# A six-layer transformer tile: exponential ahead of both squares, logarithms grouped, sum of p ahead of the rotary parts

## The chip, the cores and the metric

The kernel runs on one core of one Trainium2 chip. The metric is the device time of one execution in microseconds (us). Three runs of the kernel before gave 2998.84, 2998.87 and 3002.41 us, so the median is 2998.87 us. The execution that was profiled took 2999.85 us, 1 us over that median.

The engines are named as the profile names them: PE (TensorE matmuls; its weight loads are listed as PEld), DVE (VectorE), ACT (ScalarE), POOL (GpSimd) and SP (SyncE, which issues the DMAs here). Each engine takes its instructions in the order written; semaphores make one engine wait for another.

## The reference

The input x is 32 sequences of 64 tokens with 128 features. Four blocks of cross attention and expert layers come first; they are not touched here. The last block, which the change touches, is a transformer of six layers. One layer computes

```python
qkv = shift_tokens(x) @ Wqkv                 # 16 heads of 64
q, k = l2norm(q) * q_scale, l2norm(k) * k_scale
q = q * cos * scale + rotate_half(q) * sin * scale      # k likewise, with 1 / scale
sim = where(mask, -max, 8 * q @ k.T)         # windows of 32 tokens and the window before
x = (softmax(sim) @ v) @ Wo + x
xn = (x' - mean) / sqrt(var + 1e-5) * g + b             # x' = shift_tokens(x)
a, gate = split(xn @ W1 + b1)
x = a * gelu(gate) @ W2 + b2 + x
```

Two places need an inverse square root: the norms of q and k, and the deviation of the layer norm. ACT computes both as exp(-0.5 * ln(.)).

## The kernel before

The transformer is `local_transformer`. Its 2048 tokens are cut into 16 *units* of two sequences (128 tokens) for the attention and 4 *groups* of four units (512 tokens) for the feed-forward part; with six layers there are 96 units and 24 groups. All engines run through the same list of *steps*, one for each unit `n`, written out in full by `steps`; `r = n % 4` and `g = n // 4` say where in its group a step stands. In step n an engine works on several units at once: unit n's scores, softmax and values, unit n-1's weighing of values, unit n+1's turned q and k, unit n+2's projections, squares and rotary parts, and one piece of the feed-forward part of an earlier group. The period of the work is therefore four steps, r = 0, 1, 2, 3.

PE's order in a step (L1132 to L1290) is: scores of unit n into psD (first instruction L1124, which adds the mask); q and k of unit n+2 into psA and psB (L1116); values of unit n into psD (L1132); weighing of unit n-1 into psC (helper, L481); turning the scaled q of unit n+1 through psA (L1159); a feed-forward piece; turning p of unit n (L1166); turning k of unit n+1 (L1159 again, psB); a last feed-forward piece or the output projection (L1177). The feed-forward piece in the middle is `hidden` (L1205) of m=2 at r=0, `centre_x` (L1185) and `outputs` (L1213) at r=1, `hidden` of m=0 at r=2. At r=3 `hidden` of m=1 stands at the end.

Three waits in that list matter. `turn(n+1, 0)` overwrites psA, so it waits until DVE has read the projected q of unit n+2 out of psA, in `rotary_parts(n+2, 0)` (L1425 and L1428, called *the parts of q* below; semaphore parts_ready); `turn(n+1, 1)` waits in the same way for the parts of k in psB. `turn_p` waits for POOL to scale p by the inverse sums (L1300). `hidden` waits for `copy_out` on ACT (L1331), because both use psC.

On ACT a step holds: the square of the projected q (L1318, psA), the exponential of unit n's p (L1378), the square of k (psB), [r=2: `shift_and_scale` L1370], copies of v, of the weighed values and of turned q (L1386, L1331, L1324), [a gelu or the layer norm's square], copies of turned p and k (L1400, L1324), then `norm` (logarithm L1337, exponential L1340), [r=1: `deviation`, L1360 and L1363], [r=3: a gelu]. The parts of q on DVE wait for the square of q. Wherever the next function needs another table, an ACT_TABLE_LOAD is put ahead of it, with the line of the instruction it serves.

On DVE a step holds: row maximum (L1471), subtraction (L1474), [r=2: `normalise` L1466, xn = xc * rstd; r=0: a gate], the parts of q, the sum of p (L1485) and its reciprocal (L1487), the parts of k, the sums of squares (L1434, L1437), and additions. On POOL: laying out x (L1292), p times the inverse sum (L1300), the sums of the rotary parts (L1278), then, once the norms are there, q and k times the inverse norms (L1284, two instructions).

Of the kernel before, what the change touches and what calls it, by code (L numbers as in the profile page):

```python
# [73 lines left out]
class Kernel:  # L74
# [12 lines left out]
    def sig(self, name):  # L87
        return self.signals[name]
# [925 lines left out]
def local_transformer(k, out):  # L1014
# [11 lines left out]
    with ExitStack() as ctx:  # L1026
# [25 lines left out]
        def is_unit(n):  # L1052
            return 0 <= n < UNITS

        def is_group(g):
            return 0 <= g < GROUPS
# [18 lines left out]
        with nc.Block() as block:  # L1075
# [238 lines left out]
            def _(act):  # L1314
# [19 lines left out]
                def norm(n):  # L1334
                    act.wait_ge(*sig("norms_clamped").got(n + 1))
                    act.wait_ge(*sig("qk_scaled").got(2 * n))
                    nc.scalar.activation(norms[:], norm_max[:], ACT.Ln, scale=NORM_UP).then_inc(  # L1337
                        sig("norms_logged").sem, 1)
                    act.wait_ge(*sig("norms_logged").got(n + 1))
                    nc.scalar.activation(norms[:], norms[:], ACT.Exp, scale=-0.5).then_inc(sig("norms_ready").sem, 1)  # L1340
# [16 lines left out]
                def deviation(g):  # L1357
                    act.wait_ge(*sig("var_ready").got(g + 1))
                    act.wait_ge(*sig("xc_scaled").got(g))
                    nc.scalar.activation(rstd[:], psC[:, GRP:2 * GRP], ACT.Ln, bias=k.eps[:, 0:1]).then_inc(  # L1360
                        sig("rstd_logged").sem, 1)
                    act.wait_ge(*sig("rstd_logged").got(g + 1))
                    nc.scalar.activation(rstd[:], rstd[:], ACT.Exp, scale=-0.5).then_inc(sig("rstd_ready").sem, 1)  # L1363
# [9 lines left out]
                def step(n, r, g):  # L1373
                    if is_unit(n + 2):
                        square(n + 2, 0)
# [3 lines left out]
                    if is_unit(n + 2):  # L1379
                        square(n + 2, 1)  # L1380
# [22 lines left out]
                    if is_unit(n + 2):  # L1403
                        norm(n + 2)
                    if r == 1 and is_group(g - 1):
                        deviation(g - 1)
                    if r == 3 and is_group(g - 1):
                        gelu(g - 1, 1)

                steps(step)  # L1410

            @block.vector
            def _(dve):
# [54 lines left out]
                def step(n, r, g):  # L1468
# [11 lines left out]
                    if is_unit(n + 2):  # L1480
                        rotary_parts(n + 2, 0)
# [6 lines left out]
                    if is_unit(n + 2):  # L1488
                        rotary_parts(n + 2, 1)
                        sum_norms(n + 2)  # L1490
# [621 lines left out]
```

## Time and profile before

| what | value |
|---|---|
| median of three runs | 2998.87 us (2998.84 to 3002.41) |
| the profiled execution | 2999.85 us, its span 2998.0 us |
| mean granted TensorE clock | 0.929 of full speed |
| PE busy | 2537.5 us (85%) |
| DVE busy | 1879.2 us (63%) |
| ACT busy | 1783.4 us (59%) |
| POOL busy | 1032.6 us (34%) |
| first step of the transformer (n=0) | at 1326.12 us |
| ACT table loads ahead of L1360 and L1363 | 24 each, 1283 ns each |

The busy shares are means over very different blocks; the transformer is a little over the last half of the span. There the four-step pattern repeats to a hundredth of a microsecond, so one group of four steps can be read in place of all. The granted clock is given as a share of the full 2.4 GHz: 1.00 is full, 0.50 is 1.2 GHz, and a stretch that holds both lies between.

### The profile page before, as it was taken

The numbers are of one execution on the slowest core, as the hardware profiler recorded it, in microseconds if no ns is written. First come the engines' busy times: TensorE is split into PE (matmuls) and PEld (weight loads), VectorE is DVE, ScalarE is ACT, GpSimd is POOL, SyncE is SP. The second block draws the span as 40 slices with busy tenths as digits, with TensorE's granted clock in tenths as the row PEclk, the third lists the DMA queues.
The fourth block names the chain that finished last, engine by engine and source line by source line (L and its number), as shares of the span: only waits on it lengthen the run. The fifth ranks groups of instructions, "written<-read, shape, count | busy, mean of one in ns | idle before, by whom it ended". The sixth has DMA issues, their size and how long they took to land.

```text
span 2998.0 us, 62576 instructions
## 1 busy us (share of the span) xinstructions
PE 2537.5 (85%) x25648; PEld 1714.4 (57%) x25648; DVE 1879.2 (63%) x2616; ACT 1783.4 (59%) x2161; POOL 1032.6 (34%) x625
## 2 busy tenths in 40 slices
PE   1899979986776997658899898999989989899986
PEld 1788856754555554435555555555555555555553
DVE  5899831125585334357777777677677777777772
ACT  1555533332333112347887888887888778887883
POOL 0000000000000000037566666666656656666650
PEclk8999989987887998769999999999999999999998
DMA  5000020002000000000000000000000000000000
GB/s 179 1 0 0 1 65 1 0 0 66 1 1 0 1 0 0 0 15 2 2 2 31 9 2 2 31 9 2 31 9 2 2 31 8 2 2 2 2 5 11
DMA packets 34028, 39.35 MB, mean 13 GB/s; under 512 B 7932, under 2 KB 28944, under 8 KB 32784
## 3 DMA queue, kind: packets, MB, share of 16 engines
q1 hardware_dynamic: 33088, 36.10, 3.9%
q8 instruction: 164, 2.69, 0.4%
q14 instruction: 56, 0.46, 0.1%
q10 hardware_dynamic: 720, 0.10, 0.0%
HBM read 35.15 MB, written 1.05 MB: 12 GB/s over the span
## 4 chain that ended last, share of the span: by engine, by line
issue 30%; POOL 21%; PE 4%; ACT 1%; DVE 1%; POOLq 0%; ACTq 0%
POOL lt_rotated L1278 14%; POOL lt_scaled L1284 6%; PE lt_psC L1205 1%; POOL lt_xs L1292 1%; PE lt_psC L1177 1%; PE lt_psC L1213 0%; PE lt_psD L1132 0%; POOL lt_p L1300 0%; PE lt_psA L1116 0%; PE lt_psD L1166 0%; ACT lt_oT L1331 0%; PE lt_psD L467 0%; PE lt_psC L481 0%; ACT lt_squares L1318 0%; POOLq L1283 0%
## 5 line engine op out<-in xcount | busy, mean ns | idle before, releaser
L1278 POOL TENSOR_TENSOR lt_rotated<-lt_straight,lt_crossed 128x1024 f32<-128x1024 f32 x192 | 450.1, 2367 | 7.5 <-DVE lt_crossed L1428 7.4
L1284 POOL TENSOR_TENSOR lt_scaled<-lt_rotated,lt_norms 128x1024 f32<-128x1024 f32 x192 | 361.2, 1903 | 261.8 <-ACT lt_norms L1340 261.8
L1300 POOL TENSOR_TENSOR lt_p<-lt_p,lt_rsum 128x1024 f32<-128x1024 f32 x96 | 182.8, 1904 | 361.7 <-DVE lt_rsum L1487 361.7
L1471 DVE TENSOR_REDUCE lt_rmax<-lt_psD 128x16 f32<-128x1024 f32 x96 | 117.6, 1225 | 173.4 <-PE lt_psD L467 173.4
L1434 DVE TENSOR_REDUCE lt_norm_sums<-lt_squares 128x32 f32<-128x2048 f32 x96 | 218.5, 2276 | 0.0
L605 POOL COPY na_kv_u<-ctxT_sb 128x512 f32 (+1 forms) x8 | 4.9, 616 | 602.5 <-SPq L596 557.2
L1205 PE MATMUL lt_psC<-lt_xn,lt_w 128*128 128x512 f32 (+1 forms) x288 | 168.0, 713 | 52.1 <-ACT lt_oT L1331 39.8
L1713 ACT ACTIVATE hT<-psH,w_l_b 128x512 f32<-128x512 f32 x160 | 109.6, 687 | 167.5 <-PE psH L1678 166.7
L1732 DVE SCALAR_TENSOR_TENSOR x_rows<-psY,route_weights,x_rows 128x128 f32 (+1 forms) x256 | 72.1, 344 | 214.4 <-PE psY L1688 213.8
L1116 PE MATMUL lt_psA<-bank,lt_xs 128*128 128x512 f32 x384 | 193.8, 628 | 4.6 <-POOL lt_xs L1292 3.3
L1132 PE MATMUL lt_psD<-bank,lt_xs 128*128 128x512 f32 x384 | 182.4, 598 | 5.2 <-DVE lt_p L1474 5.2
L1116 PE MATMUL lt_psB<-bank,lt_xs 128*128 128x512 f32 x384 | 181.3, 594 | 0.4 <-issue 0.4
L1318 ACT ACTIVATE lt_squares<-lt_psA 128x1024 f32<-128x1024 f32 x96 | 97.9, 1019 | 137.8 <-PE lt_psA L1116 137.8
L1177 PE MATMUL lt_psC<-lt_oT,bank 128*128 128x256 f32 x768 | 173.8, 379 | 0.9 <-ACT lt_gl L1346 0.9
L1400 ACT COPY lt_pT<-lt_psD 128x1024 f32<-128x1024 f32 x96 | 97.7, 1017 | 105.6 <-PE lt_psD L1166 105.4
L1159 PE MATMUL lt_psA<-ident_sb,lt_scaled 128*128 128x128 f32 x768 | 110.2, 289 | 58.5 <-DVE lt_crossed L1428 58.3
L1177 PEld LDWEIGHTS lt_psC<-lt_oT,bank 128*128 128x128 f32 x768 | 142.2, 190 | 19.7 <-issue 2.4
L481 PEld LDWEIGHTS lt_psC<-lt_pT,lt_v 64*64 64x64 f32 x6144 | 99.1, 135 | 75.7 <-issue 75.7
L1166 PEld LDWEIGHTS lt_psD<-ident_sb,lt_p 128*128 128x128 f32 x768 | 92.3, 146 | 87.2 <-issue 87.2
L1425 DVE TENSOR_TENSOR lt_straight<-lt_psA,lt_tables 128x1024 f32<-128x1024 f32 x96 | 117.6, 1225 | 37.9 <-ACT lt_squares L1318 37.7
L1166 PE MATMUL lt_psD<-ident_sb,lt_p 128*128 128x128 f32 x768 | 105.6, 283 | 41.1 <-POOL lt_p L1300 41.1
L275 PE MATMUL l_psA<-l_feats,l_spread 128*128 128x128 f32 x1024 | 120.8, 280 | 21.8 <-ACT l_feats L441 21.7
(287 smaller groups left out, 5880.2 us busy)
## 6 DMA issues: line engine op xcount, KB each, us to landing
bank<-in_L_Wqkv SPq DMA_DIRECT2D x6, 1536.0 KB, 8.3
l_bj<-in_boxes_row SPq DMA_DIRECT2D x1, 4096.0 KB, 12.0
bank<-in_L_Wo SPq DMA_DIRECT2D x6, 512.0 KB, 10.2
bank<-in_L_ffn_w SPq DMA_DIRECT2D x1, 2048.0 KB
lt_w<-in_L_W SPq DMA_DIRECT2D x6, 341.0 KB
w_l_W<-in_L_ffn_W SPq DMA_DIRECT2D x3, 512.0 KB, 6.1
ctxT_sb<-in_ctxT SPq DMA_DIRECT2D x1, 1024.0 KB, 9.0
w_l_w<-in_L_ffn_W SPq DMA_DIRECT2D x2, 512.0 KB
```

Of the source, the lines that this page charges most:

```text
L275: last = nc.tensor.matmul(psA[:, h * P:(h + 1) * P], spread[:, c, 2 * h:2 * h + 2, :], feats[:, c, :], start=(c == 0), stop=(c == 3))
L1116: last = nc.tensor.matmul(ps[:, c * GRP:(c + 1) * GRP], seen_by(n), wqkv[l % 2][:, at:at + GRP], start=True, stop=True)
L1132: last = nc.tensor.matmul(psD[:, c * GRP:(c + 1) * GRP], seen_by(n), wqkv[layer_of(n) % 2][:, at:at + GRP], start=True, stop=True)
L1166: last = nc.tensor.transpose(psD[:, h * P:(h + 1) * P], p[:, h * P:(h + 1) * P], ident[:])
L1177: last = nc.tensor.matmul(psC[:, GRP:GRP + 2 * P], wo[g // NG % 2][:, h, :], oT[pair % 2][:, h, :], start=(h == 0), stop=(h == HP - 1))
L1205: last = nc.tensor.matmul(psC[0:rows, which * GRP:(which + 1) * GRP], w1[l % 2][:, at:at + rows], xn[:], start=True, stop=True)
L1278: nc.gpsimd.tensor_tensor(rotated[:, which, :], straight[:, which, :], crossed[:, which, :], ALU.add).then_inc(sig("qk_rotated").sem, 1)
L1284: nc.gpsimd.tensor_tensor(v3(scaled[:, which, :], H), v3(rotated[:, which, :], H), cols(norms[:, which * H:(which + 1) * H]), ALU.mult).th ...
L1300: nc.gpsimd.tensor_tensor(v3(p[:], H), v3(p[:], H), cols(rsum[:]), ALU.mult).then_inc(sig("p_ready").sem, 1)
L1425: nc.vector.tensor_tensor(v3(straight[:, which, :], H), rows, table(0, 0, DH), ALU.mult)
L1434: nc.vector.tensor_reduce(norm_sums[:, :, 0], squares[:].rearrange("p w (h e) -> p (w h) e", h=H), AX.X, ALU.add).then_inc(sig("norms_summ ...
L1471: nc.vector.tensor_reduce(rmax[:], v3(psD[:], H), AX.X, ALU.max).then_inc(sig("max_ready").sem, 1)
```

## The change

PE, POOL and SP keep their instructions in the same order. Three things move on ACT and DVE:

- ACT: the exponential of p now stands ahead of both squares (before: between them).
- ACT: `norm` and `deviation` are each split in two. At r=1 the two logarithms stand together, then the two exponentials.
- DVE: the sum of p and its reciprocal stand ahead of the parts of q and the parts of k (before: between them).

```diff
@@ -1331,11 +1331,13 @@
                     nc.scalar.copy(dst, psC[:].rearrange("p (b h i) -> p b h i", b=SPT, h=HP)).then_inc(
                         sig("oT_ready").sem, 1)
 
-                def norm(n):
+                def log_norms(n):
                     act.wait_ge(*sig("norms_clamped").got(n + 1))
                     act.wait_ge(*sig("qk_scaled").got(2 * n))
                     nc.scalar.activation(norms[:], norm_max[:], ACT.Ln, scale=NORM_UP).then_inc(
                         sig("norms_logged").sem, 1)
+
+                def root_norms(n):
                     act.wait_ge(*sig("norms_logged").got(n + 1))
                     nc.scalar.activation(norms[:], norms[:], ACT.Exp, scale=-0.5).then_inc(sig("norms_ready").sem, 1)
 
@@ -1354,11 +1356,13 @@
                     nc.scalar.activation(xsq[:], psC[:, GRP:2 * GRP], ACT.Square)
                     nc.scalar.copy(xc[:], psC[:, GRP:2 * GRP]).then_inc(sig("xc_ready").sem, 1)
 
-                def deviation(g):
+                def log_variance(g):
                     act.wait_ge(*sig("var_ready").got(g + 1))
                     act.wait_ge(*sig("xc_scaled").got(g))
                     nc.scalar.activation(rstd[:], psC[:, GRP:2 * GRP], ACT.Ln, bias=k.eps[:, 0:1]).then_inc(
                         sig("rstd_logged").sem, 1)
+
+                def root_variance(g):
                     act.wait_ge(*sig("rstd_logged").got(g + 1))
                     nc.scalar.activation(rstd[:], rstd[:], ACT.Exp, scale=-0.5).then_inc(sig("rstd_ready").sem, 1)
 
@@ -1371,12 +1375,11 @@
                                          scale=vecs[l % 2][:, 2 * FT:2 * FT + 1]).then_inc(sig("xn_ready").sem, 1)
 
                 def step(n, r, g):
-                    if is_unit(n + 2):
-                        square(n + 2, 0)
                     if is_unit(n):
                         act.wait_ge(*sig("p_shifted").got(n + 1))
                         nc.scalar.activation(p[:], p[:], ACT.Exp, scale=scale).then_inc(sig("p_exp").sem, 1)
                     if is_unit(n + 2):
+                        square(n + 2, 0)
                         square(n + 2, 1)
                     if r == 2 and is_group(g - 1):
                         shift_and_scale(g - 1)
@@ -1401,9 +1404,13 @@
                     if is_unit(n + 1):
                         copy_turned(n + 1, 1)
                     if is_unit(n + 2):
-                        norm(n + 2)
+                        log_norms(n + 2)
                     if r == 1 and is_group(g - 1):
-                        deviation(g - 1)
+                        log_variance(g - 1)
+                    if is_unit(n + 2):
+                        root_norms(n + 2)
+                    if r == 1 and is_group(g - 1):
+                        root_variance(g - 1)
                     if r == 3 and is_group(g - 1):
                         gelu(g - 1, 1)
 
@@ -1477,8 +1484,6 @@
                         normalise(g - 1)
                     if r == 0 and is_group(g - 2):
                         gate(g - 2, 1)
-                    if is_unit(n + 2):
-                        rotary_parts(n + 2, 0)
                     if is_unit(n):
                         dve.wait_ge(*sig("p_exp").got(n + 1))
                         dve.wait_ge(*sig("p_ready").got(n))
@@ -1486,6 +1491,7 @@
                         dve.wait_ge(*sig("sum_ready").got(n + 1))
                         nc.vector.reciprocal(rsum[:], rsum[:]).then_inc(sig("inv_ready").sem, 1)
                     if is_unit(n + 2):
+                        rotary_parts(n + 2, 0)
                         rotary_parts(n + 2, 1)
                         sum_norms(n + 2)
                     if r == 0 and is_group(g - 2):
```

The first place is the end of an r=1 step and the start of an r=2 step on ACT. lt_norms are the norms of q and k, lt_rstd is the deviation, lt_p the probabilities, lt_squares the squares. Before:

```order
L1337 ACT_TABLE_LOAD
L1337 ACTIVATE lt_norms<-lt_norm_max 128x32
L1340 ACT_TABLE_LOAD
L1340 ACTIVATE lt_norms<-lt_norms 128x32
L1360 ACT_TABLE_LOAD
L1360 ACTIVATE lt_rstd<-lt_psC,eps_sb 128x512
L1363 ACT_TABLE_LOAD
L1363 ACTIVATE lt_rstd<-lt_rstd 128x512
L1318 ACTIVATE lt_squares<-lt_psA 128x1024
L1378 ACTIVATE lt_p<-lt_p 128x1024
```

And now:

```order
L1337 ACT_TABLE_LOAD
L1337 ACTIVATE lt_norms<-lt_norm_max 128x32
L1362 ACTIVATE lt_rstd<-lt_psC,eps_sb 128x512
L1342 ACT_TABLE_LOAD
L1342 ACTIVATE lt_norms<-lt_norms 128x32
L1367 ACTIVATE lt_rstd<-lt_rstd 128x512
L1380 ACTIVATE lt_p<-lt_p 128x1024
L1318 ACTIVATE lt_squares<-lt_psA 128x1024
```

Two table loads are gone, the logarithm of the deviation stands ahead of the exponential of the norms, and the exponential of p ahead of the square of psA.

The second place is DVE in the same r=2 step: maximum, subtraction, the layer norm's product lt_xn, then the parts (lt_straight, lt_crossed) of q from psA and of k from psB. Before:

```order
L1471 TENSOR_REDUCE lt_rmax<-lt_psD 128x16
L1474 TENSOR_TENSOR lt_p<-lt_psD,lt_rmax 128x1024
L1466 TENSOR_TENSOR lt_xn<-lt_xc,lt_rstd 128x512
L1425 TENSOR_TENSOR lt_straight<-lt_psA,lt_tables 128x1024
L1428 TENSOR_TENSOR lt_crossed<-lt_psA,lt_tables 128x16x32 x2
L1485 TENSOR_REDUCE lt_rsum<-lt_p 128x16
L1487 RECIPROCAL lt_rsum<-lt_rsum 128x16
L1425 TENSOR_TENSOR lt_straight<-lt_psB,lt_tables 128x1024
L1428 TENSOR_TENSOR lt_crossed<-lt_psB,lt_tables 128x16x32 x2
```

And now:

```order
L1478 TENSOR_REDUCE lt_rmax<-lt_psD 128x16
L1481 TENSOR_TENSOR lt_p<-lt_psD,lt_rmax 128x1024
L1473 TENSOR_TENSOR lt_xn<-lt_xc,lt_rstd 128x512
L1490 TENSOR_REDUCE lt_rsum<-lt_p 128x16
L1492 RECIPROCAL lt_rsum<-lt_rsum 128x16
L1432 TENSOR_TENSOR lt_straight<-lt_psA,lt_tables 128x1024
L1435 TENSOR_TENSOR lt_crossed<-lt_psA,lt_tables 128x16x32 x2
L1432 TENSOR_TENSOR lt_straight<-lt_psB,lt_tables 128x1024
L1435 TENSOR_TENSOR lt_crossed<-lt_psB,lt_tables 128x16x32 x2
```

The sum and the reciprocal have moved ahead of the two lines of psA; the parts of q and of k follow each other.

The third place is ACT from the gelu at the end of an r=3 step into the r=0 step. Before:

```order
L1346 ACT_TABLE_LOAD
L1346 ACTIVATE lt_gl<-lt_psC,lt_vecs 128x512
L1318 ACTIVATE lt_squares<-lt_psA 128x1024
L1378 ACT_TABLE_LOAD
L1378 ACTIVATE lt_p<-lt_p 128x1024
L1318 ACTIVATE lt_squares<-lt_psB 128x1024
```

And now:

```order
L1348 ACT_TABLE_LOAD
L1348 ACTIVATE lt_gl<-lt_psC,lt_vecs 128x512
L1380 ACT_TABLE_LOAD
L1380 ACTIVATE lt_p<-lt_p 128x1024
L1318 ACTIVATE lt_squares<-lt_psA 128x1024
L1318 ACTIVATE lt_squares<-lt_psB 128x1024
```

The number of table loads there is the same; the load and the exponential have moved ahead of the square of psA.

## Rows read from the trace of the kernel before

**Rows 1.** Stretches, one per step, r=0 to 3: length, busy (instructions) per engine, clock, DMA.

```profile
1657.64:1675.31 17.67, 16.17 (x187) 10.57 (x186) 12.38 (x14) 17.49 (x20) 11.55 (x7) 1.00 0.01 3
1675.31:1691.17 15.86, 15.46 (x177) 8.72 (x176) 13.06 (x16) 9.81 (x13) 10.55 (x6) 1.00 0.12 32
1691.17:1710.52 19.35, 16.19 (x186) 10.72 (x187) 12.28 (x14) 19.13 (x22) 10.56 (x6) 1.00 0.02 4
1710.52:1724.68 14.16, 12.65 (x172) 7.68 (x171) 11.78 (x14) 9.15 (x11) 9.54 (x6) 1.00 0.01 1
```

**Rows 2.** Stretches: the r=2 step of the three groups after that; columns as in rows 1.

```profile
1758.20:1778.55 20.35, 17.68 (x187) 11.46 (x188) 12.28 (x14) 19.14 (x22) 10.54 (x6) 0.92 0.00 1
1826.23:1846.69 20.46, 17.70 (x187) 11.41 (x188) 12.62 (x15) 19.12 (x22) 10.56 (x6) 0.92 0.01 2
1894.37:1916.57 22.20, 19.18 (x187) 12.43 (x188) 12.38 (x14) 19.26 (x22) 10.54 (x6) 0.85 0.01 1
```

**Rows 3.** Timeline, r=0 step: start us, us, engine, line, op, out<-in, count [idle before].

```profile
1661.57 0.69 ACT L1346 ACTIVATE lt_gl<-lt_psC,lt_vecs 128x512 f32<-128x512 f32 x1
...
1663.19 1.28 ACT L1378 ACT_TABLE_LOAD   x1
...
1664.49 1.06 ACT L1378 ACTIVATE lt_p<-lt_p 128x1024 f32<-128x1024 f32 x1
...
1664.60 1.16 PE L481 MATMUL lt_psC<-lt_pT,lt_v 64*64 64x64 f32 x64
...
1665.58 1.22 DVE L1485 TENSOR_REDUCE lt_rsum<-lt_p 128x16 f32<-128x1024 f32 x1
...
1665.77 1.06 PE L1159 MATMUL lt_psA<-ident_sb,lt_scaled 128*128 128x128 f32 x8
...
1667.00 1.16 DVE L1425 TENSOR_TENSOR lt_straight<-lt_psB,lt_tables 128x1024 f32<-128x1024 f32 x1
...
1668.08 1.27 DVE L1428 TENSOR_TENSOR lt_crossed<-lt_psB,lt_tables 128x512 f32<-128x512 f32 x2
...
1668.33 1.95 PE L1205 MATMUL lt_psC<-lt_xn,lt_w 128*85 128x512 f32 x4 [1.49 <-ACT lt_oT L1331]
```

**Rows 4.** Timeline, r=1 step, DVE and PE.

```profile
1678.32 1.22 DVE L1474 TENSOR_TENSOR lt_p<-lt_psD,lt_rmax 128x1024 f32<-128x1024 f32 x1
...
1682.28 1.16 PE L481 MATMUL lt_psC<-lt_pT,lt_v 64*64 64x64 f32 x64
...
1683.37 1.09 PE L1159 MATMUL lt_psA<-ident_sb,lt_scaled 128*128 128x128 f32 x8
```

**Rows 5.** Timeline, r=2 step, ACT, POOL, DVE and PE.

```profile
1693.97 0.23 ACT L1340 ACTIVATE lt_norms<-lt_norms 128x32 f32<-128x32 f32 x1
...
1694.28 3.76 POOL L1284 TENSOR_TENSOR lt_scaled<-lt_rotated,lt_norms 128x1024 f32<-128x1024 f32 x2 [3.80 <-ACT lt_norms L1340]
...
1697.51 0.63 ACT L1363 ACTIVATE lt_rstd<-lt_rstd 128x512 f32<-128x512 f32 x1
...
1698.17 0.69 DVE L1466 TENSOR_TENSOR lt_xn<-lt_xc,lt_rstd 128x512 f32<-128x512 f32 x1 [2.75 <-ACT lt_rstd L1363]
...
1701.65 1.06 PE L1159 MATMUL lt_psA<-ident_sb,lt_scaled 128*128 128x128 f32 x8 [2.34 <-DVE lt_crossed L1428]
...
1703.53 1.95 PE L1205 MATMUL lt_psC<-lt_xn,lt_w 128*128 128x512 f32 x4 [0.82 <-issue]
```

**Rows 6.** Timeline, r=3 step, DVE's subtraction and PE turning k.

```profile
1713.54 1.23 DVE L1474 TENSOR_TENSOR lt_p<-lt_psD,lt_rmax 128x1024 f32<-128x1024 f32 x1
...
1722.08 1.04 PE L1159 MATMUL lt_psB<-ident_sb,lt_scaled 128*128 128x128 f32 x8
```

**Rows 7.** Timeline of the first block, a POOL copy twice, once beside a DVE multiply.

```profile
106.83 0.30 POOL L256 COPY l_ctx_u<-ctxT_sb 128x128 f32 x1 [21.04 <-PE l_psB L298]
...
360.80 1.22 DVE L403 TENSOR_TENSOR l_p<-l_p,l_rsum 128x1024 f32<-128x1024 f32 x1
...
361.09 1.09 POOL L256 COPY l_ctx_u<-ctxT_sb 128x128 f32<-128x128 f32 x1 [18.63 <-PE l_psB L298]
```

## Prediction

> **What bounds the kernel now.** I read the table of stretches first, one stretch per step of a group. The four steps take 17.67, 15.86, 19.35 and 14.16 us, 67.04 together [rows 1]; PE is busy for all but 1.50, 0.40, 3.16 and 1.51 of that (length less busy), more than any other engine except ACT at r=0 and r=2, where ACT works 17.49 and 19.13 us. So PE sets the pace, and what can be gained is the time in which it waits; what delays one of its waits is lost.
>
> Then I compared groups. The same r=2 step takes 20.35, 20.46 and 22.20 us in the three groups that follow, with the same DVE and ACT work but a granted clock of 0.92, 0.92 and 0.85 [rows 2]: for part of the step PE runs at 1.2 in place of 2.4 GHz. From the means, low time is (1 - 0.92) x 2 x 20.35 = 3.3 us twice and 0.30 x 22.20 = 6.7 us once. Against 19.35 us that costs 1.00, 1.11 and 2.85 us, on the mean of four groups 1.24, so a group takes 68.28 us. What precedes it is PE's longest pause in a group: 2.34 us ahead of turning q and 0.82 more ahead of the hidden matmuls [rows 5]. At r=0 a pause of 1.49 us [rows 3] comes with a full clock [rows 1].
>
> Last I read the timeline of single steps for what ends PE's waits. At r=2 it is ACT: with two roots of two loads each it reaches the squares late, DVE's parts of q wait for them, and turning q waits for the parts.
>
> **Step r=0: the sum now holds turning q up.** ACT's order from the gelu on was square of q, load, exponential; now load, exponential, square. The gelu ends at 1662.26, load to exponential is 1664.49 - 1663.19 = 1.30, so the exponential runs from 1663.57 to 1664.63 [rows 3]. DVE's sum follows at 1664.67. From the sum to the next parts is 1667.00 - 1665.58 = 1.42, and such parts take 1668.08 + 1.27 - 1667.00 = 2.35 [rows 3], so the parts of q end at 1668.44 and turning q starts, with the 0.13 us that other hand-overs here take, at 1668.57 in place of 1665.77. PE ended its weighing at 1665.76 [rows 3] and now pauses for 2.8 us. The hidden matmuls, which before waited for ACT's copy until 1668.33, follow some 1.0 us after turning q began, at 1669.55: **+1.2 us**. ACT's own chain is as long as before, as the same instructions are only exchanged. p is ready a microsecond earlier, which helps nobody: turning p stands behind the hidden matmuls.
>
> **Step r=1.** The subtraction ends at 1679.54 [rows 4]; exponential 1.05 us, sum, reciprocal and parts of q (1.42 + 2.35) with three hand-overs end at 1684.47, turning q starts at 1684.6 in place of 1683.37, where PE had no pause (weighing ended at 1683.44 by its modelled end) [rows 4]. Some 0.2 us of wait ahead of centring x goes, so **+1.0 us**. ACT is not late: its two squares are exchanged with an exponential that could start 0.25 us earlier.
>
> **Step r=3.** By the same sum from 1713.54 [rows 6] the parts of q end at 1719.7 and the parts of k 2.33 later, at 1722.0; turning k starts at 1722.08 today [rows 6]. PE's pause ahead of turning p moves ahead of turning q: **0**, at most +0.1.
>
> **Step r=2: the gain.** Two loads of 1.30 us go, so the deviation's root ends at 1698.14 - 2.60 = 1695.54, or 4.37 us into the step that begins at 1691.17 [rows 5]. The norms' root comes later by the deviation's logarithm, about 0.70 (the 512-column gelu takes 0.69 [rows 3]): POOL starts scaling at 1694.28 + 0.70 = 1694.98 [rows 5], two instructions of 1.88, ending at 1696.86 and 1698.74.
>
> Now `normalise`, at the head of DVE's queue behind the subtraction, is ready at 1695.6, in the middle of POOL's first scaling; before it started at 1698.17, after both [rows 5]. What that costs is shown from the other side only: a POOL copy of 0.30 us took 1.09 us when a DVE multiply of two SBUF tensors ran across it, and ended 0.16 us behind that multiply [rows 7]. `normalise` also reads two SBUF tensors (xc and rstd). The bounds are no wait at all and a wait for both scalings; I take the middle, a wait for the first one, since normalise asks before the second starts.
>
> The Trainium skill (SBUF — State Buffer, Who interferes with whom) says that a VectorE instruction with two SBUF inputs and a GpSimd instruction that reads SBUF exclude each other, whichever comes second standing still until the first is through. The trace agrees for POOL as the second (the 1.09 us); no row shows DVE as the second.
>
> With that wait normalise ends near 1697.5, and the sum, which stands behind it, starts then; parts of q end 1.42 + 2.35 later at 1701.3, turning q starts at 1701.4 (1701.65 before) and the hidden matmuls a microsecond later at 1702.4 in place of 1703.53 [rows 5]: **-1.1 us**. Without any wait the sum starts behind the exponential at 1696.6, and the hidden matmuls at 1701.45: -2.05. Behind both scalings normalise ends at 1699.4 and it is +0.7.
>
> **The sum.** At a full clock: 1.2 + 1.0 + 0 - 1.1 = +1.1 us a group. The clock: the 2.8 us pause at r=0 is longer than the 2.34 us after which the clock fell in three groups of four, so I let it fall there as often; at r=2 the pause shrinks to about 2.1 us without the second one, and I let it stay up. A fall costs more at r=0. Behind turning q PE now works through to the end of the step, so low time costs its half: 1.7 us for 3.3 and 3.4 for 6.7, on the mean (1.7 + 1.7 + 3.4) / 4 = 1.7 against 1.24 today: +0.46. Together +1.56 us a group. Of the 24 groups the first and the last lack some of these pieces, which leaves 22: +34 us. The unchanged first blocks, and the steps without feed-forward work (bounded as r=3), count as nothing. On the profiled execution's 2999.85 us that gives **3034 us**; the median of the runs is 1 us lower.
>
> The Trainium skill (ScalarE: Activation LUTs, What ACT_TABLE_LOAD costs) puts a switch of tables at about 2.66 us, load and drain together. The trace has 1.30 us from a load to the next exponential. By the page two loads fewer would be 5.3 us, but the exponential of p would still wait for the subtraction, and the sum would be the same.
>
> **Rivals.**
> - *No wait of normalise, clock as above.* For it: no row shows DVE held by POOL. r=2 gains 2.05, so +0.15 at a full clock and +0.61 with falls: 22 x 0.61 = +13, **3013 us**. 22%.
> - *normalise behind both scalings.* POOL's two instructions run as one stretch of 3.76 us today [rows 5], and nothing shows that DVE would get in between. Then r=2 loses 0.7 and PE pauses for 4 us there as well as 2.8 at r=0: +2.9 at a full clock, and falls in both steps of each group at 1.7 to 3.4 each, less 1.24. With 1.7 for each that is +5.1 a group: **3112 us**. 12%.
> - *The clock stays up (the other side).* One mechanism: today's falls come with a second pause 1.1 us behind the first; a single pause, even of 2.8 us, may leave PE's clock at 2.4 GHz, as 1.49 us does. Then the 1.24 us of a group come back. With a free normalise 0.15 - 1.24 = -1.09 a group, -24 us: **2976 us**. It turns faster where falls cost under 1.09 a group, that is under one short fall in two groups. Against it: the pause at r=0 is longer than the first one today. 15%.
> - *The delayed parts of q hold nobody*, because turning q has slack that I did not see: then r=0 and r=1 cost nothing and r=2 gains 1.1, the falls stay: about -20 us, **2980 us**. The wait is written in `turn`, so 4%.
> - *It does nothing that can be told*: gains and losses of 1 to 2 us a group cancel: **3000 us**. 7%.
>
> **How the numbers follow.** My forecast has 40%. Runs of this kernel differ by up to 0.12%, so a difference below 0.2% (6 us) can't be told from none. Faster takes the two cases near 2978 less a little, with a thin tail of the others: 18%. Same takes the cancelling case and the lower part of the free normalise: 13%. Slower is the rest, 69%. The range holds the forecast, the free normalise and most of the clock's case at the lower end; it leaves out the dearest one: 2974 to 3080 us. The forecast alone spans 3015 (falls as cheap as today, r=2 at -1.5) to 3070 (a long fall in nearly every group).
>
> **What will show it.** In the timeline of the changed kernel: at r=0 turning q 11 us into the step behind a pause of some 2.8 us that DVE's lt_crossed ends; at r=1 and r=3 a pause of about 1.2 us at the same place; at r=2 no load between L1337's logarithm and the deviation's, and lt_xn of DVE taking about 1.9 us in place of 0.69 (free: 0.69 near 4.4 us into the step; behind both: 3.8). In the stretches: half-clock time in the r=0 steps rather than at r=2, and four steps of about 18.9, 16.9, 18.2 and 14.2 us where the clock is full. I am wrong if turning q at r=0 starts right behind the weighing, if lt_xn keeps its 0.69 us, or if the granted clock of the transformer rises to 1.00.

## The result and the profile after

| what | before | after |
|---|---|---|
| median | 2998.87 us (2998.49 to 3002.41, five runs) | 3018.19 us (3017.37 to 3019.36, five runs) |
| ratio, with its 95% interval | | 1.0061 [1.0046, 1.0076] |
| span of the profiled execution | 2998.0 us | 3017.6 us |
| mean granted clock | 0.929 | 0.932 |
| DVE, ACT busy | 1879.2, 1783.4 us | 1907.8, 1718.1 us |
| mean of groups 2 to 21 | 68.27 us | 69.31 us |

The kernel became slower, by 19 us. The forecast was 3034 us for the profiled execution, which took 3019.36, so it lay 15 us too high. ACT works 65 us less, most of it the table loads that are gone (48 of 1.28 us are 62 us), and the end still comes later: ACT is not what sets it.

The first view is the table of stretches, one line for each step of a group whose clock stays full (r=0 to 3): length, then busy time and instructions of PE, PEld, DVE, ACT and POOL, the granted clock, and DMA. These lines answer [rows 1].

```profile
1659.07:1677.79 18.72, 15.94 (x187) 10.58 (x186) 12.34 (x14) 17.13 (x20) 10.61 (x6) 1.00 0.01 3
1677.79:1694.47 16.68, 15.24 (x177) 8.69 (x176) 13.07 (x16) 9.95 (x13) 10.59 (x6) 1.00 0.11 30
1694.47:1712.26 17.79, 15.95 (x186) 10.70 (x187) 13.39 (x14) 16.13 (x20) 10.97 (x6) 1.00 0.02 5
1712.26:1726.49 14.23, 12.68 (x171) 7.68 (x170) 11.78 (x14) 9.44 (x11) 10.60 (x6) 1.00 0.00 1
```

PE's work is the same to 0.3 us a step; its idle time moved. r=0 and r=1 lose 1.05 and 0.82 us against [rows 1], r=2 gains 1.56, r=3 loses 0.07: together +0.38. Most groups are not like this one. The same view of the r=0 step of the four groups that follow:

```profile
1726.49:1746.85 20.36, 17.58 (x188) 11.63 (x186) 12.43 (x14) 17.56 (x20) 10.58 (x6) 0.92 0.00 1
1795.55:1817.20 21.65, 18.87 (x187) 12.24 (x186) 12.43 (x14) 17.55 (x20) 10.58 (x6) 0.84 0.00 1
1866.71:1886.93 20.22, 17.44 (x187) 11.64 (x186) 12.43 (x14) 17.55 (x20) 10.60 (x6) 0.92 0.01 2
1935.63:1954.36 18.73, 15.95 (x188) 10.58 (x187) 12.34 (x14) 17.14 (x20) 10.61 (x6) 1.00 0.01 2
```

In [rows 2] the clock fell at r=2; now it falls (part of the step runs at 1.2 GHz) at r=0 in 15 of the groups 2 to 21, and such a fall adds 1.4 to 3.0 us to the 18.72. So one group can't be read in place of all, in either kernel: before, r=0, 1 and 3 repeat to 0.01 us, but r=2 takes 19.35 us in five of these groups and 20.3 to 22.2 in the others, and repeats only after four groups. Groups are therefore compared by their means. The timeline of the r=0 step at full clock (start, duration, engine, line, instruction, count, idle time before it and what ended it) shows the pause:

```profile
1664.96 1.06 ACT L1380 ACTIVATE lt_p<-lt_p 128x1024 f32<-128x1024 f32 x1
...
1666.05 1.22 DVE L1490 TENSOR_REDUCE lt_rsum<-lt_p 128x16 f32<-128x1024 f32 x1 [1.62 <-ACT lt_p L1380]
...
1668.55 1.28 DVE L1435 TENSOR_TENSOR lt_crossed<-lt_psA,lt_tables 128x512 f32<-128x512 f32 x2
...
1669.97 1.06 PE L1159 MATMUL lt_psA<-ident_sb,lt_scaled 128*128 128x128 f32 x8 [2.78 <-DVE lt_crossed L1435]
...
1670.87 1.88 PE L1205 MATMUL lt_psC<-lt_xn,lt_w 128*85 128x512 f32 x4
```

In [rows 3] turning q ran without a pause 8.13 us into the step, since DVE had done the parts of q while ACT did the exponential. Now DVE stands idle for 1.62 us until the exponential is done, sums, then makes the parts, and PE pauses for 2.78 us. The hidden matmuls start 11.80 us into the step in place of 10.69.

At r=2 the timeline of the same group answers [rows 5]:

```profile
1695.73 0.23 ACT L1337 ACTIVATE lt_norms<-lt_norm_max 128x32 f32<-128x32 f32 x1
1695.87 0.67 ACT L1362 ACTIVATE lt_rstd<-lt_psC,eps_sb 128x512 f32<-128x512 f32 x1
1696.56 1.28 ACT L1342 ACT_TABLE_LOAD   x1
1697.85 0.23 ACT L1342 ACTIVATE lt_norms<-lt_norms 128x32 f32<-128x32 f32 x1
1697.98 0.61 ACT L1367 ACTIVATE lt_rstd<-lt_rstd 128x512 f32<-128x512 f32 x1
1698.16 4.21 POOL L1284 TENSOR_TENSOR lt_scaled<-lt_rotated,lt_norms 128x1024 f32<-128x1024 f32 x2 [6.46 <-ACT lt_norms L1342]
...
1698.64 1.97 DVE L1473 TENSOR_TENSOR lt_xn<-lt_xc,lt_rstd 128x512 f32<-128x512 f32 x1
...
1700.53 1.21 DVE L1490 TENSOR_REDUCE lt_rsum<-lt_p 128x16 f32<-128x1024 f32 x1
...
1704.44 1.06 PE L1159 MATMUL lt_psA<-ident_sb,lt_scaled 128*128 128x128 f32 x8 [1.83 <-DVE lt_crossed L1435]
...
1705.34 1.88 PE L1205 MATMUL lt_psC<-lt_xn,lt_w 128*128 128x512 f32 x4
```

No load stands between the two logarithms. DVE's lt_xn lies across POOL's two scalings, and each pays: 1.97 us in place of 0.69, and 4.21 in place of 3.76 [rows 5]. Turning q still waits, 1.83 us in place of 2.34.

### The profile page after: what moved, and what is told of

It is laid out like the page before. It is cut to its first block, busy times and chain, and to the rows that moved or that the text cites. A ratio compares the mean times of both kernels' runs of the same rounds, so it can differ in the third digit from the quotient of the medians.

```text
span 3017.6 us, 62530 instructions
## 1 busy us (share of the span) xinstructions
PE 2524.4 (84%) x25648; PEld 1718.1 (57%) x25648; DVE 1907.8 (63%) x2616; ACT 1718.1 (57%) x2115; POOL 1046.9 (35%) x625
## 3 DMA queue, kind: packets, MB, share of 16 engines
HBM read 35.15 MB, written 1.05 MB: 12 GB/s over the span
## 4 chain that ended last, share of the span: by engine, by line
PE 22%; DVE 15%; issue 10%; ACT 9%; ACTq 0%; POOL 0%; POOLq 0%; DVEq 0%
PE lt_psC L1177 6%; DVE lt_crossed L1435 5%; DVE lt_rsum L1490 4%; PE lt_psC L1205 4%; PE lt_psA L1159 3%; ACT lt_p L1380 3%; PE lt_psB L1159 2%; DVE lt_rmax L1478 2%; DVE lt_p L1481 2%; PE lt_psC L1213 2%; PE lt_psD L467 2%; PE lt_psD L1166 2%; ACT L1337 2%; DVE lt_straight L1432 1%; ACT L1342 1%
## 5 line engine op out<-in xcount | busy, mean ns | idle before, releaser
L1284 POOL TENSOR_TENSOR lt_scaled<-lt_rotated,lt_norms 128x1024 f32<-128x1024 f32 x192 | 371.6, 1956 | 455.4 <-ACT lt_norms L1342 455.4
L1159 PE MATMUL lt_psA<-ident_sb,lt_scaled 128*128 128x128 f32 x768 | 117.1, 302 | 168.0 <-DVE lt_crossed L1435 168.0
L1159 PEld LDWEIGHTS lt_psA<-ident_sb,lt_scaled 128*128 128x128 f32 x768 | 93.9, 155 | 179.7 <-issue 179.6
L1380 ACT ACTIVATE lt_p<-lt_p 128x1024 f32<-128x1024 f32 x96 | 101.4, 1057 | 164.4 <-DVE lt_p L1481 164.1
L1324 ACT COPY lt_qT<-lt_psA 128x1024 f32<-128x1024 f32 x96 | 97.5, 1016 | 142.6 <-PE lt_psA L1159 142.6
L1490 DVE TENSOR_REDUCE lt_rsum<-lt_p 128x16 f32<-128x1024 f32 x96 | 116.8, 1217 | 91.7 <-ACT lt_p L1380 91.7
L1205 PE MATMUL lt_psC<-lt_xn,lt_w 128*128 128x512 f32 (+1 forms) x288 | 160.9, 687 | 9.9 <-ACT lt_xn L1374 4.3
L176 PE MATMUL ln_psT<-ident_sb,ln_sq 128*128 128x128 f32 x128 | 28.6, 416 | 131.0 <-DVE ln_sq L146 131.0
```

Of the source, the lines that this page charges most:

```text
L1159: last = nc.tensor.transpose(ps[:, h * P:(h + 1) * P], scaled[:, which, h * P:(h + 1) * P], ident[:])
L1205: last = nc.tensor.matmul(psC[0:rows, which * GRP:(which + 1) * GRP], w1[l % 2][:, at:at + rows], xn[:], start=True, stop=True)
L1284: nc.gpsimd.tensor_tensor(v3(scaled[:, which, :], H), v3(rotated[:, which, :], H), cols(norms[:, which * H:(which + 1) * H]), ALU.mult).th ...
L1380: nc.scalar.activation(p[:], p[:], ACT.Exp, scale=scale).then_inc(sig("p_exp").sem, 1)
L1490: nc.vector.tensor_reduce(rsum[:], v3(p[:], H), AX.X, ALU.add).then_inc(sig("sum_ready").sem, 1)
```

## The experiments

Theory: the two moves (exponential first, sum first) cost time because DVE's parts of q no longer lie beside ACT's exponential; grouped logarithms gain; the clock adds what its falls behind PE's long pauses cost. The rivals are in the expectations. Group means are over groups 2 to 21. Each ratio is to the kernel before as it ran beside the kernel of its row (its median lay between 2998.87 and 3000.09 us).

| kernel | median us | ratio to before, 95% | r=0, 1, 2, 3, mean us | group mean |
|---|---|---|---|---|
| before | 2998.87 | | 17.67, 15.86, 20.59, 14.15 | 68.27 |
| after | 3018.19 | 1.0061 [1.0046, 1.0076] | 20.05, 16.68, 18.33, 14.25 | 69.31 |
| e1, logarithms alone | 2942.80 | 0.9812 [0.9795, 0.9828] | 17.68, 15.86, 17.99, 14.15 | 65.67 |
| e2, both moves alone | 3102.87 | 1.0351 [1.0333, 1.0368] | 20.35, 16.68, 21.77, 14.25 | 73.06 |
| e3, exponential first alone | 3088.40 | 1.0299 [1.0281, 1.0316] | 18.92, 16.24, 20.52, 16.06 | 71.74 |
| e4, sum first alone | 3170.86 | 1.0573 [1.0556, 1.0591] | 21.39, 16.96, 22.92, 14.53 | 75.80 |
| e5, after, weighing twice | 2990.03 | 0.9969 [0.9958, 0.9979] | 18.75, 16.69, 18.33, 14.25 | 68.02 |
| e6, after, r=0 as before | 2965.89 | 0.9891 [0.9876, 0.9906] | 17.64, 16.68, 18.16, 14.25 | 66.73 |
| e7, after, scaling behind lt_xn | 3003.25 | 1.0010 [1.0001, 1.0019] | 20.33, 16.68, 17.24, 14.25 | 68.51 |
| e8, e1 and scaling behind lt_xn | 2911.82 | 0.9705 [0.9692, 0.9718] | 17.68, 15.86, 16.50, 14.15 | 64.19 |

**e1: the logarithms alone.** The order of exponential, squares, sum and parts stays that of before; `norm` and `deviation` are split in two as in the change, which this cut leaves out.

```diff
                     if is_unit(n + 2):
-                        norm(n + 2)
+                        log_norms(n + 2)
+                    if r == 1 and is_group(g - 1):
+                        log_variance(g - 1)
+                    if is_unit(n + 2):
+                        root_norms(n + 2)
                     if r == 1 and is_group(g - 1):
-                        deviation(g - 1)
+                        root_variance(g - 1)
```

> Only the grouped logarithms; the exponential and the sum of p stand where they stood before. Theory of PE's pauses: r=0, r=1 and r=3 keep the lengths of the kernel before (17.67, 15.86, 14.15 us). At r=2 the squares come 2.6 us earlier, but normalise meets POOL's scaling and takes 1.97 us as it does now; the parts of q then end 8.4 us into the step, turning q pauses 0.4 us, the hidden matmuls start at 9.5 in place of 12.4, and turning p, which waits for the late sum, makes the step 17.1 us. No pause over 1.5 us is left, so the clock stays at 2.4 GHz: 64.8 us a group against 68.3, 22 groups, some 2923 us. Rival, the loads saved are worth nothing because normalise's wait eats them: 2995 to 3005 us.

Measured: 2942.80 us, 56 us under before. The sign is settled: this part gains, by 2.60 us a group. The size missed by 20 us, and the steps tell where most of it is: r=2 is 17.23 us in most groups but 20.2 to 20.3 in every fourth (groups 3, 7, 11, ...), (17.99 - 17.23) x 20 = 15 us in all. These are the steps in which DVE also makes the next layer's rotary tables. The timeline of one, POOL, DVE and PE:

```profile
1812.88 4.21 POOL L1284 TENSOR_TENSOR lt_scaled<-lt_rotated,lt_norms 128x1024 f32<-128x1024 f32 x2 [4.38 <-ACT lt_norms L1342]
1813.37 1.97 DVE L1474 TENSOR_TENSOR lt_xn<-lt_xc,lt_rstd 128x512 f32<-128x512 f32 x1
1815.26 2.12 DVE L1426 TENSOR_TENSOR lt_tables<-lt_rotary,lt_gains 128x256 f32<-128x256 f32 x1
...
1819.98 1.92 PE L1159 MATMUL lt_psA<-ident_sb,lt_scaled 128*128 128x128 f32 x8 [2.64 <-DVE lt_crossed L1436]
```

The tables read two SBUF tensors too. They asked while POOL's second scaling ran and took 2.12 us (0.42 in the kernel before), PE paused for 2.64 us ahead of turning q, and turning took 1.92 us in place of 1.06: PE is at 1.2 GHz for a part of these steps, whose granted clock is 0.92. In ordinary groups of e1 the pause there is 0.47 us.

**e2: both moves, without the logarithms.**

```diff
-                    if is_unit(n + 2):
-                        square(n + 2, 0)
                     if is_unit(n):
                         act.wait_ge(*sig("p_shifted").got(n + 1))
...
                     if is_unit(n + 2):
+                        square(n + 2, 0)
                         square(n + 2, 1)
...
-                    if is_unit(n + 2):
-                        rotary_parts(n + 2, 0)
                     if is_unit(n):
                         dve.wait_ge(*sig("p_exp").got(n + 1))
...
                     if is_unit(n + 2):
+                        rotary_parts(n + 2, 0)
                         rotary_parts(n + 2, 1)
```

> The exponential ahead of both squares and the sum ahead of the parts, without the grouped logarithms. Theory of pauses: r=0, r=1, r=3 as in the changed kernel (18.7, 16.7, 14.2 us); at r=2 the exponential waits for the deviation until 6.9 us, the sum starts at 8.0, the parts of q end at 11.7, PE pauses 3.7 us, the step is 19.8 us at a full clock, and the clock falls at r=0 and at r=2: 69.4 us plus some 3.5 for the falls, 3090 to 3110 us. normalise takes 0.69 us here. Rival, the loss of the changed kernel is normalise's wait for POOL: without that wait these two moves cost nothing or little, 2990 to 3010 us.

Measured: 3102.87 us, inside the theory's range; the rival falls, since lt_xn keeps its 0.69 us here and the loss is there. The r=2 step in the timeline:

```profile
1713.22 0.69 DVE L1465 TENSOR_TENSOR lt_xn<-lt_xc,lt_rstd 128x512 f32<-128x512 f32 x1 [2.75 <-ACT lt_rstd L1363]
1714.16 1.22 DVE L1482 TENSOR_REDUCE lt_rsum<-lt_p 128x16 f32<-128x1024 f32 x1 [0.26 <-ACT lt_p L1376]
...
1718.09 1.94 PE L1159 MATMUL lt_psA<-ident_sb,lt_scaled 128*128 128x128 f32 x8 [3.73 <-DVE lt_crossed L1427]
```

With four loads ahead of it lt_xn comes late as in [rows 5], and now the exponential and the sum stand between it and the parts of q: a pause of 3.73 us, and PE at 1.2 GHz behind it. So the moves cost 4.79 us a group alone, and 3.64 on top of the logarithms (69.31 - 65.67); the logarithms are worth 2.60 alone and 3.75 on top of the moves.

**e3: the exponential first, DVE as before** (the first half of e2's diff).

> Only the exponential ahead of both squares; DVE has the parts of q ahead of the sum as before. Theory of pauses: the parts of q now wait for the later square and the sum waits for the parts, so both of PE's waits come later. r=0 19.1, r=1 16.4, r=2 20.1, r=3 15.7 us at a full clock, with pauses of 2.4 and 3.3 us at r=0 and r=2 and falls there: some 74.8 us a group, 3130 to 3150 us. Rival, the order of ACT alone is free because the exponential and the square take the same time: 2995 to 3005 us.

Measured: 3088.40 us: the sign is as expected, the time 42 to 62 us under the range. One of its groups, r=0 as a stretch and in the timeline:

```profile
2043.33:2062.45 19.12, 16.13 (x187) 10.49 (x186) 12.34 (x14) 17.59 (x20) 11.54 (x7) 1.00 0.01 2
```

```profile
2049.26 1.06 ACT L1376 ACTIVATE lt_p<-lt_p 128x1024 f32<-128x1024 f32 x1
2050.22 1.00 ACT L1318 ACTIVATE lt_squares<-lt_psA 128x1024 f32<-128x1024 f32 x1
...
2051.26 1.23 DVE L1424 TENSOR_TENSOR lt_straight<-lt_psA,lt_tables 128x1024 f32<-128x1024 f32 x1 [2.53 <-ACT lt_squares L1318]
...
2053.83 1.06 PE L1159 MATMUL lt_psA<-ident_sb,lt_scaled 128*128 128x128 f32 x8 [2.37 <-DVE lt_crossed L1427]
...
2057.22 1.06 PE L1166 MATMUL lt_psD<-ident_sb,lt_p 128*128 128x128 f32 x8 [0.61 <-POOL lt_p L1300]
```

DVE waits 2.53 us for the square behind the exponential, though the sum of p could have run. PE pauses for 2.37 us, and the step is 1.45 us longer than before, but its clock is full, as it is at r=0 in 19 of the 20 groups; most r=2 steps still fall (16 of 20). r=2 takes no longer than before on the mean (20.52 and 20.59), r=1 0.38 and r=3 1.9 more. So at r=0 the exponential's move costs what it delays; the fall that I had expected there did not come, and that is a part of the miss.

**e4: the sum first, ACT as before** (the second half of e2's diff).

> Only the sum of p ahead of the parts of q; ACT as before. Theory of pauses: the parts of q wait for the sum, the sum for the exponential, which stands behind the square. r=1 16.9 and r=3 14.3 us; at r=0 the exponential ends at 7.9, the parts of q at 11.7, pause 3.7, step 19.7; at r=2 the parts end at 12.7, pause 4.6, step 20.6 us at a full clock; falls in both: 75.5 us a group, 3140 to 3180 us. Rival, the sum's place matters little because POOL gets p earlier and turning p no longer waits at r=3: 2985 to 3005 us.

Measured: 3170.86 us, inside the range. Turning q at r=0 and at r=2 of one group:

```profile
1774.48 1.06 PE L1159 MATMUL lt_psA<-ident_sb,lt_scaled 128*128 128x128 f32 x8 [3.69 <-DVE lt_crossed L1428]
...
1812.05 1.94 PE L1159 MATMUL lt_psA<-ident_sb,lt_scaled 128*128 128x128 f32 x8 [4.65 <-DVE lt_crossed L1428]
```

The sum waits for an exponential that stands behind a square which DVE does not need yet. This move alone is dearer than both together (7.53 us a group, 4.79 in e2; e3 alone 3.47): the exponential has to come forward with the sum. None of the three orders is as short as before's, in which ACT's exponential and DVE's parts of q run side by side.

**e5: is it the pause that lowers the clock?** The changed kernel with the 64 weighing matmuls at r=0 issued twice; the first pass is overwritten by the second, so PE only gets more to do.

```diff
+                    if r == 0 and g >= 2:
+                        weighted_values(nc, psC, v[n % 2], pT)
                     weighted_values(nc, psC, v[n % 2], pT).then_inc(sig("o_ready").sem, 1)
```

> The changed kernel with its 64 small matmuls of weighing done twice in each r=0 step from group 2 on (the same result written again), so that 1.1 us of the 2.8 us pause ahead of turning q is filled with work that nobody needs. No dependency gets shorter. Theory of pauses and clock: a pause of 1.7 us leaves the clock up at r=0; the step stays at 18.7 us, a group at 67.4 in place of 69.3, 22 groups, some 2976 us, faster although it does more. Rival, the falls of the clock come with the amount of work in the step, or cost nothing because PE waits anyway: 3015 to 3045 us.

Measured: 2990.03 us, 28 us under the changed kernel and under the kernel before as well, with 1 us of PE's work more in each group. An r=0 step in the table of stretches, and its PE in the timeline:

```profile
1651.38:1670.11 18.73, 16.88 (x251) 11.51 (x250) 12.34 (x14) 17.14 (x20) 10.60 (x6) 1.00 0.01 3
```

```profile
1658.35 2.10 PE L481 MATMUL lt_psC<-lt_pT,lt_v 64*64 64x64 f32 x128
...
1662.29 1.07 PE L1161 MATMUL lt_psA<-ident_sb,lt_scaled 128*128 128x128 f32 x8 [1.85 <-DVE lt_crossed L1437]
```

Turning q starts where it did, 10.91 us into the step (10.90 in the changed kernel); only the pause is 1.85 us in place of 2.78, and the step is 18.73 us in all but two groups, with a full clock in all 20. So falls cost the changed kernel 20.05 - 18.75 = 1.30 us a group at r=0, and they hang on the idle pause and not on the amount of work, which grew. The result is 14 us over what I expected, most of it at r=2 (18.33 - 17.79 = 0.54 a group, 12 us): the clock still falls in four of the 20 steps, three of them with the tables, and each step with tables is 0.8 us longer even at a full clock (18.6 in place of 17.79).

**e6: the order of before at r=0 alone.**

```diff
                 def step(n, r, g):
+                    old = r == 0 and g >= 2
+                    if old and is_unit(n + 2):
+                        square(n + 2, 0)
...
                     if is_unit(n + 2):
-                        square(n + 2, 0)
+                        if not old:
+                            square(n + 2, 0)
```

The same `old` decides on DVE whether `rotary_parts(n + 2, 0)` stands ahead of the sum or behind it.

> The changed kernel with the old order of exponential, square, sum and parts in the r=0 steps from group 2 on alone. Theory of pauses: r=0 returns to 17.7 us with a pause of 1.5, no fall there; r=1, r=2, r=3 as in the changed kernel (16.7, 17.8, 14.2): 66.4 us a group, some 2954 us; up to 2985 if the 1.83 us pause at r=2 makes the clock fall in every second group. Rival, the loss is normalise's wait for POOL at r=2, which stays: only the 1.05 us of r=0 come back, 2995 us.

Measured: 2965.89 us, 52 us under the changed kernel. r=0 is 17.64 us in every group, as before, and r=1 and r=3 keep the times of the changed kernel, as does r=2 outside its falls, of which two are left: 2.4 of the 3.64 us that the moves cost stand at r=0, some 1.1 as delay (18.72 - 17.64) and 1.3 as clock.

**e7: lt_xn's wait taken away in the changed kernel.** POOL scales behind lt_xn instead of beside it.

```diff
                         pool.wait_ge(*sig("norms_ready").got(n + 3))
+                        if r == 1 and is_group(g - 1):
+                            pool.wait_ge(*sig("xc_scaled").got(g))
                         scale_by_norm(n + 2, 0)
```

> The changed kernel with one more wait on POOL: in r=1 steps the scaling of q and k by the norms starts only when normalise is done, so normalise no longer runs beside a scaling. If normalise's length comes from POOL: it falls from 1.97 to 0.69 us, the sum starts 0.65 us earlier (the exponential ends then), r=2 is 17.15 us; with the falls at r=0 as they are, 22 x 0.65 = 14 us, some 3004 us (2994 to 3012, as the falls may shift). Rival, its length comes from elsewhere (ACT's reads or the late root): 1.97 us stays and POOL is late, 3018 to 3030 us. If the whole loss was this wait: 2999 us or less.

Measured: 3003.25 us, 15 us under the changed kernel. All instructions of lt_xn in the changed kernel and then in e7 (count, lowest, median and highest duration in ns):

```profile
L1473 DVE TENSOR_TENSOR lt_xn<-lt_xc,lt_rstd x24: 693/1966/1969, 1421.8 to 2992.1; 128x512 f32<-128x512 f32 x24
```

```profile
L1475 DVE TENSOR_TENSOR lt_xn<-lt_xc,lt_rstd x24: 689/690/693, 1420.9 to 2972.2; 128x512 f32<-128x512 f32 x24
```

The wait is gone and r=2 is 17.12 us in place of 17.79, as expected (17.15); in the groups with tables it is 17.6. POOL is held back and PE doesn't wait for it: PE's only long pause at r=2 is the 1.16 us ahead of turning q, in the groups with tables 1.63. Some of the gain went again at r=0, where the clock now fell in 19 of the 20 groups (15 in the changed kernel; 20.33 us on the mean, 20.05 there).

**e8: the logarithms alone, with e7's wait.** The diffs of e1 and e7 on the kernel before.

> Only the grouped logarithms, and POOL's scaling in r=1 steps behind normalise. Theory of pauses: the parts of q at r=2 end 0.9 us earlier than with the logarithms alone, and POOL is free for p at 9.0 us: r=2 is 16.4 to 16.6 us, a group 64.2, some 2908 us, and faster than the logarithms alone by 10 to 15 us. Rival, POOL's scaling starts a microsecond later and this shows in p or in turning: the same as the logarithms alone, or slower by up to 10 us.

Measured: 2911.82 us, 88 us or 2.95% under the kernel before as it ran beside it (3000.09 us), and the fastest of all. The r=2 step, as stretch and in the timeline:

```profile
1610.35:1626.85 16.50, 16.19 (x187) 10.73 (x188) 12.20 (x14) 16.35 (x20) 10.55 (x6) 1.00 0.01 2
```

```profile
1614.52 0.69 DVE L1476 TENSOR_TENSOR lt_xn<-lt_xc,lt_rstd 128x512 f32<-128x512 f32 x1
1615.34 3.77 POOL L1284 TENSOR_TENSOR lt_scaled<-lt_rotated,lt_norms 128x1024 f32<-128x1024 f32 x2 [5.70 <-DVE lt_xn L1476]
1618.42 1.09 PE L1159 MATMUL lt_psA<-ident_sb,lt_scaled 128*128 128x128 f32 x8
1619.82 1.98 PE L1205 MATMUL lt_psC<-lt_xn,lt_w 128*128 128x512 f32 x4 [0.31 <-ACT lt_oT L1333]
```

lt_xn and POOL's scaling stand one behind the other at 0.69 and 3.77 us, turning q has no pause, PE idles 0.31 us in the step (16.50 - 16.19), and all groups take 64.17 to 64.22 us at a full clock.

## Why the prediction came out as it did

The direction stood, and with it the waits and the overlap of lt_xn with POOL that were forecast. The time lay 15 us under the forecast, since several terms of the sum were off. Step by step:

- **r=0, +1.2 us: measured +1.05.** The pause of 2.78 us ended by lt_crossed is the one predicted (2.8). Hidden matmuls began 0.90 us behind turning q, not 1.0. e6 shows that the moves are the cause.
- **r=1, +1.0: measured +0.82; r=3, 0 to +0.1: +0.07.** Turning q at r=1 starts 9.29 us into the step as worked out (before 8.06); behind it the waits ahead of centring x and of the outputs gave back 0.40 us, where I had put 0.2. The pause ahead of turning q is in both steps 1.16 us (about 1.2 predicted):

```profile
1687.08 1.07 PE L1159 MATMUL lt_psA<-ident_sb,lt_scaled 128*128 128x128 f32 x8 [1.16 <-DVE lt_crossed L1435]
...
1721.55 1.06 PE L1159 MATMUL lt_psA<-ident_sb,lt_scaled 128*128 128x128 f32 x8 [1.16 <-DVE lt_crossed L1435]
```

- **r=2, -1.1: measured -1.56. This is the step that missed in size.** The choice of bound was right: lt_xn waits for the first scaling and not the second, 1.97 us where about 1.9 stood. But I put the two logarithms end to end (0.70) where the engine runs the second 0.14 us behind the first. POOL so began 3.69 us into the step in place of 3.81, the sum 6.06 in place of 6.33, and turning q 9.97 in place of 10.23. The hidden matmuls followed 0.90 us later and not a whole microsecond, 10.87 us into the step in place of 11.23; that is 0.36 of the 0.46 us, and the rest of the step was 0.07 shorter than before.
- **The sum at a full clock, +1.1: measured +0.38.** The first three terms erred to the same side, by 0.15, 0.18 and 0.46 us, and of a small difference between losses and gains a third was left.
- **The clock, +0.46: measured +0.66** ((69.31 - 67.42) - (68.27 - 67.04), what the mean lies over a group at a full clock). That falls come at r=0 in three groups of four came out (15 of 20), and e5 shows the pause as their cause; they cost 1.3 us a group in place of 1.7, as only two of them were long and the short ones cost 1.4 to 1.7. That r=2 is free of them is the step that failed here: 0.54 us a group stand there. In every fourth group the next layer's tables are made there, and they come out beside POOL's second scaling now, 0.71 us in place of 0.42. The parts of q follow so late that the pause is 2.64 us. In four of five such steps the clock falls (20.28 us); the fifth keeps it, and shows 0.8 us of mere delay (18.59 in place of 17.79):

```profile
1833.89:1852.48 18.59, 15.95 (x186) 10.70 (x187) 14.16 (x15) 16.12 (x20) 11.21 (x6) 1.00 0.01 2
```

```profile
1841.35 0.71 DVE L1425 TENSOR_TENSOR lt_tables<-lt_rotary,lt_gains 128x256 f32<-128x256 f32 x1
...
1844.66 1.06 PE L1159 MATMUL lt_psA<-ident_sb,lt_scaled 128*128 128x128 f32 x8 [2.64 <-DVE lt_crossed L1435]
```

- **From the group to the kernel, 22 x 1.56 = +34: measured +19.6 between the spans.** Twenty groups give 20 x 1.04 = +20.8, the last two and the end +0.7, the blocks ahead, which the change does not touch, +2.3. The first eight steps, which I had put at nothing, gain 4.2: a fall at r=2 of group 1 is gone (17.79 us, 20.24 before), and in the step n=0 of the kernel before PE paused for 2.33 us ahead of turning p, which then took 1.94 us; with the moves the pauses are 1.01 us ahead of turning q and 0.39 ahead of turning k, turning p takes 1.04 and the step 15.40 in place of 17.95.
- **What was luck.** Errors cancelled. The sum at a full clock was 0.72 us a group too dear and the first eight steps' gain was left out; against that stand the 0.54 us at r=2 that I did not forecast. Without those 0.54 us the loss would have been 0.50 us a group in place of 1.04, half as far from nothing.
- **The rivals.** A free normalise (3013 us) lies nearer to 3018 than the forecast, but its own sign is absent: lt_xn takes 1.97 us, and e7 shows what its freedom is worth, 0.67 us a step. A wait for both scalings would need 3.8 us. That the clock stays up is refuted by the falls at r=0; e5, in which those falls are gone, lies under before, on the side where that rival stood. That the delayed parts hold nobody falls by the pause of 2.78 us. That nothing can be told falls by the ratio, whose interval begins 0.46% above 1, where runs of one kernel differ by 0.12%.

DVE as the second waited for POOL's first scaling (lt_xn 1.97 us, and 0.69 in e7 where the scaling stands behind it), and POOL's second scaling waited for DVE in turn (4.21 us for the two, 3.77 in e8). By this the trace agrees from the other side too with the rule of the Trainium skill (SBUF — State Buffer, Who interferes with whom) that the two exclude each other. On the loads the measured figure decides: the load at L1342 starts at 1696.56 us and the exponential behind it at 1697.85, 1.29 us later, and without two loads the deviation's root ends 2.85 us earlier in its step (4.12 in place of 6.97). The Trainium skill (ScalarE: Activation LUTs, What ACT_TABLE_LOAD costs) has 2.66 us for one switch; the trace does not agree.

What stays open: what decides a fall beside the length of the pause. Five of the 20 r=0 steps of the changed kernel kept a full clock, four behind the same 2.78 us and one behind 3.10 us. e3's pause of 2.37 us at r=0 came with a full clock in 14 of 15 steps, while the 2.34 us of [rows 5] at r=2 come with a fall in three groups of four. And the 1.83 us at r=2, which keeps a full clock in the changed kernel, came with 0.91 in one step of e5 and one of e6. So a longer pause makes a fall likelier here, but its length alone does not decide.

## What to carry to other kernels

Before an instruction is moved forward for the engine that wants its result sooner, look at what ran beside it: here DVE's parts of q filled ACT's exponential, and putting p first on both engines made one wait for the other, and PE, which turns q before p, lost ahead of q what p gained. Take a change of several parts to pieces: one part gained 1.9% and hid under two that cost 3.5%. When an engine's work becomes early, look whom it now meets: the logarithms brought lt_xn into POOL's scaling, and one wait that kept them apart gained another 1.1% (2942.80 to 2911.82).

## What the runs showed of the hardware

- More matmuls made the program faster: 64 useless ones in the pause at r=0 took 28 us off the whole, since the pause of 2.78 us came with a granted clock of 0.84 to 0.92 in 15 of the 20 r=0 steps and the one of 1.85 us with 1.00 in all 20.
- DVE gets in between two GpSimd instructions that stand in a row: lt_xn asked 0.48 us after POOL's first scaling began and was through after 1.97 us, while POOL's pair grew by 0.45 us only. An instruction that asks during the second one pays too: the tables in e1, 2.12 us in place of 0.42.
- Two activations of one table overlap: the 512-column logarithm began 0.14 us after the 32-column one, whose record is 0.23 us long.
